# Routed experts: the second product over 128 + 48 rows in place of 88 + 88

### What does this kernel compute?

```python
def body(acc, ew):
    w13_e, w2_e, e = ew
    coef = jnp.sum(jnp.where(topk_ids == e, topk_w, 0.0), axis=-1)
    h = _silu_and_mul(x @ w13_e.T)
    acc = acc + (h @ w2_e.T).astype(jnp.float32) * coef[:, None]
    return (acc, None)
...
x = x + 0.5 * _L0_ffn_ref(_layernorm(x, axis=-1), ...)
x = x + _L0_attn_ref(_layernorm(x, axis=-1), ...)
x = x + 0.5 * _L0_ffn_ref(_layernorm(x, axis=-1), ...)
```

### What was edited?

The hidden values are transposed in pieces of 128 channels: channels 0 to 127, and a second window of 128 channels that places channels 128 to 175 on rows 0 to 47 (even tiles) or 64 to 111 (odd tiles). The second product runs over 128 rows for each tile; at every odd tile the 48-row parts of two tiles follow, on rows 0 to 47 and on rows 64 to 111, each into its own bank. ScalarE copies the last 48 rows of the expert's second weights into `w2r` for each tile, at the rows where the tile's part stands. `w2` is loaded as 128 rows and twice 48 rows. VectorE copies two tiles' results in one instruction. `hT` has four buffers in place of two.

```diff
-HK = I // 2
+HR = I - P
...
+        HT = 4
...
-        hid = part([P, 2, I])
-        hT = part([HK, 2, 2 * P])
+        hid = part([P, 2, 2 * P])
+        hT = part([P, HT, 2 * P])
+        w2r = part([P, 2, E])
...
                     for c in range(2):
-                        m = t.transpose(bank[4 + h][0:HK, c * P:(c + 1) * P], hid[:, h, c * HK:(c + 1) * HK], ident[:, :])
+                        first = c * (P - h * P // 2)
+                        m = t.transpose(bank[4 + h][:, c * P:(c + 1) * P], hid[:, h, first:first + P], ident[:, :])
                     m.then_inc(s["r_tr"], 1)
                 if has(2):
                     h = r % 2
                     need(t, s["r_hT"], o + i - 1 + AHEAD)
                     need(t, s["r_ys"], o + i - 1)
-                    for c in range(2):
-                        m = t.matmul(bank[6 + h][:, 0:E], hT[:, h, c * P:(c + 1) * P],
-                                     w2[0:HK, c, bass.ds(expert[r - 2] * E, E)], start=(c == 0), stop=(c == 1))
-                    m.then_inc(s["r_down"], 1)
+                    t.matmul(bank[6 + h][:, 0:E], hT[:, (r - 2) % HT, 0:P], w2[:, 0, bass.ds(expert[r - 2] * E, E)],
+                             start=True, stop=False, skip_group_check=True)
+                    if h:
+                        need(t, s["wr"], o + i - 1)
+                        for h in range(2):
+                            rows = slice(h * P // 2, h * P // 2 + HR)
+                            m = t.matmul(bank[6 + h][:, 0:E], hT[rows, (r - 3 + h) % HT, P:2 * P], w2r[rows, (r - 3) // 2 % 2, :],
+                                         start=False, stop=True, skip_group_check=True)
+                        m.then_inc(s["r_down"], 2)
...
                 if has(1):
                     h = (r - 1) % 2
                     need(a, s["r_tr"], o + i + AHEAD)
-                    need(a, s["r_down"], o + i)
-                    a.activation(hT[:, h, :], bank[4 + h][0:HK, 0:2 * P], ACT.Copy).then_inc(s["r_hT"], 1)
+                    need(a, s["r_down"], o + i - 2)
+                    a.activation(hT[:, (r - 1) % HT, :], bank[4 + h][:, 0:2 * P], ACT.Copy).then_inc(s["r_hT"], 1)
+                    rows = slice(h * P // 2, h * P // 2 + HR)
+                    e = expert_of(a, i - 1)
+                    need(a, s["r_down"], o + i - 1 - h)
+                    a.activation(w2r[rows, (r - 1) // 2 % 2, :], w2[rows, 1, bass.ds(e * E, E)], ACT.Copy).then_inc(s["wr"], 1)
...
-                if has(2):
+                if r % 2 and has(2):
                     need(v, s["r_down"], o + i - 1 + AHEAD)
-                    v.wait_ge(st[(r - 2) % RING], 16 * (L * STORES + RING + n * (UNROLL // RING) + (r - 2) // RING))
-                    v.tensor_copy(ys[:, (r - 2) % RING, :], bank[6 + r % 2][:, 0:E]).then_inc(s["r_ys"], 1)
+                    q = (r - 3) % RING
+                    for k in range(2):
+                        v.wait_ge(st[q + k], 16 * (L * STORES + RING + n * (UNROLL // RING) + (r - 3) // RING))
+                    v.tensor_copy(ys[:, q:q + 2, :], banks[:, 6 * 512:].rearrange("p (k e) -> p k e", k=2)[:, :, 0:E]).then_inc(s["r_ys"], 2)
...
-                sp.dma_start(w2[0:HK, :, :], d["w2"].rearrange("(k p) n -> p k n", p=HK)).then_inc(s_w["expert"], 16)
+                sp.dma_start(w2[:, 0, :], d["w2"][0:P, :]).then_inc(s_w["expert"], 16)
+                for first in (0, P // 2):
+                    sp.dma_start(w2[first:first + HR, 1, :], d["w2"][P:I, :]).then_inc(s_w["expert"], 16)
```

More of the change, by code:

```diff
@@ L168, in build @@
         mo = sems("mo", "stats aggr veps rstd xn xt xnT logits lg gate member rank rk slots rc1 rc2 "
-                  "tc vals valsT ready ex wc cchain rk0 u_up u_act u_hid u_down u_acc comb pad got0 got1 got2 got3 weighed "
+                  "tc vals valsT ready wr ex wc cchain rk0 u_up u_act u_hid u_down u_acc comb pad got0 got1 got2 got3 weighed "
                   "ld0 ld1 ld2 ld3 r_tx r_idx r_xT r_up r_act r_hid r_tr r_hT r_down r_ys")
@@ L705, in step @@
                     need(a, s["r_tr"], o + i + AHEAD)
-                    need(a, s["r_down"], o + i)
-                    a.activation(hT[:, h, :], bank[4 + h][0:HK, 0:2 * P], ACT.Copy).then_inc(s["r_hT"], 1)
+                    need(a, s["r_down"], o + i - 2)
[4 more added lines that the diff above has]
+                    a.activation(w2r[rows, (r - 1) // 2 % 2, :], w2[rows, 1, bass.ds(e * E, E)], ACT.Copy).then_inc(s["wr"], 1)
             need(a, s["u_hid"], (L * B + EARLY) * NC)
+            a.wait_ge(s_w["expert"], 64 * (L + 1))
+            need(a, s["ready"], L + 1)
             copy_x(0, 0)
@@ L724, in step @@
                     need(v, s["r_tr"], o + i + 1)
-                    v.tensor_tensor(hid[:, r % 2, :], sg[:, r % 2, :], bank[2 + r % 2][:, I:2 * I], ALU.mult).then_inc(s["r_hid"], 1)
-                if has(2):
+                    v.tensor_tensor(hid[:, r % 2, 0:I], sg[:, r % 2, :], bank[2 + r % 2][:, I:2 * I], ALU.mult).then_inc(s["r_hid"], 1)
+                if r % 2 and has(2):
                     need(v, s["r_down"], o + i - 1 + AHEAD)
-                    v.wait_ge(st[(r - 2) % RING], 16 * (L * STORES + RING + n * (UNROLL // RING) + (r - 2) // RING))
-                    v.tensor_copy(ys[:, (r - 2) % RING, :], bank[6 + r % 2][:, 0:E]).then_inc(s["r_ys"], 1)
+                    q = (r - 3) % RING
+                    for k in range(2):
+                        v.wait_ge(st[q + k], 16 * (L * STORES + RING + n * (UNROLL // RING) + (r - 3) // RING))
+                    v.tensor_copy(ys[:, q:q + 2, :], banks[:, 6 * 512:].rearrange("p (k e) -> p k e", k=2)[:, :, 0:E]).then_inc(s["r_ys"], 2)
             need(v, s["ready"], L + 1)
@@ L797, in moe_tensor @@
                 shared_tensor(t, L, si)
-            t.wait_ge(s_w["expert"], 32 * (L + 1))
+            t.wait_ge(s_w["expert"], 64 * (L + 1))
             need(t, mo["ready"], L + 1)
```

### What did one profiled run look like?

The page is one execution under the profiler, slowest core; times in us unless marked ns, Lnnn a source line. Parts: engine busy times, 40 slices in busy tenths (PEclk is TensorE's granted clock), DMA queues, the critical chain, the costliest instruction groups (busy, mean ns, idle before and its releaser), DMA issues. The chain is left out here.

```text
span 2292.4 us, 39606 instructions
## 1 busy us (share of the span) xinstructions
PE 2049.9 (89%) x10172; PEld 1329.1 (58%) x10173; DVE 1190.0 (52%) x3444; ACT 920.9 (40%) x2097; POOL 712.0 (31%) x828
## 2 busy tenths in 40 slices
PE   6999999999896699999997989999999998677767
PEld 4556777777553245555554555677777755556655
DVE  4542333333576577777764544333333366565664
ACT  1112333333473266666654111333333365344343
POOL 4776333333303111111100677533333300111010
PEclk9999999999997599999999999999999998887887
DMA  9523333333362433333321622333333353000000
GB/s 311 190 105 123 104 105 107 104 104 104 109 184 73 144 109 102 104 102 104 108 85 45 224 105 108 122 105 106 105 102 106 97 175 119 0 10 10 19 10 28
DMA packets 122859, 239.32 MB, mean 104 GB/s; under 512 B 21526, under 2 KB 88470, under 8 KB 120342
## 3 DMA queue, kind: packets, MB, share of 16 engines
q1 hardware_dynamic: 94102, 159.70, 23.2%
q0 software_dynamic: 27648, 77.89, 9.1%
q10 hardware_dynamic: 992, 0.27, 0.1%
HBM read 127.95 MB, written 109.45 MB: 104 GB/s over the span
## 5 line engine op out<-in xcount | busy, mean ns | idle before, releaser
L774 POOL DMA_INDIRECT choices_out<-work x288 | 276.1, 959 | 464.4 <-DVE work L729 454.9
L659 PE MATMUL bank<-w,work 128*128 x1152 | 391.6, 462 | 0.0
L676 PE MATMUL bank<-w,work 88*128 x1152 | 296.1, 379 | 0.0
L1306 DVE TENSOR_REDUCE work<-bank 128x1 f32<-128x384 f32 (+3 forms) x352 | 220.7, 637 | 113.1 <-PE bank L1048 112.4
L1219 ACT ACTIVATE work<-bank 128x512 f32<-128x512 f32 (+1 forms) x352 | 192.7, 555 | 161.9 <-PE bank L1080 158.7
L659 PEld LDWEIGHTS bank<-w,work 128*128 128x128 f32 x1152 | 195.8, 190 | 64.7
L343 PE MATMUL bank<-work,w 128*128 128x512 f32 x440 | 206.3, 620 | 1.5 <-ACT work L408 0.8
L693 ACT ACTIVATE work<-bank 128x256 f32<-128x256 f32 x288 | 110.3, 383 | 240.9 <-PE bank L642 222.1
L676 PEld LDWEIGHTS bank<-w,work 88*128 88x128 f32 x1152 | 195.6, 190 | 15.8
L358 PE MATMUL bank<-ws,work 128*128 128x256 f32 (+1 forms) x768 | 195.4, 400 | 6.3 <-DVE work L606 6.3
L725 DVE TENSOR_TENSOR work<-work,bank 128x176 f32<-128x176 f32 x288 | 97.1, 337 | 186.1 <-ACT work L702 185.4
(11 more groups left out here) (238 smaller groups left out, 3432.2 us busy)
## 6 DMA issues: line engine op xcount, KB each, us to landing
work<-slots_in SPq DMA_DIRECT2D x288, 136.0 KB, 2.2
work<-choices_out SPq DMA_DIRECT2D x64, 512.0 KB, 4.1
pieces<-work SPq DMA_DIRECT2D x96, 256.0 KB, 3.7
w<-pieces SPq DMA_DIRECT2D x64, 384.0 KB
w<-in_w SPq DMA_DIRECT2D x2, 5632.0 KB
w<-in_w SPq DMA_DIRECT2D x2, 2816.0 KB
choices_out<-work POOLq DMA_INDIRECT x288
X<-in_L_attn_x SPq DMA_DIRECT2D x8, 512.0 KB, 9.7
```

The costliest lines, as they stand in the source:

```text
L659: m = t.matmul(bank[2 + r % 2][:, 0:2 * I], xT[:, r % 2, k * P:(k + 1) * P], w13[:, k, bass.ds(expert[r] * (2 * I), 2 * I)], start=(k == 0 ...
L676: m = t.matmul(bank[6 + h][:, 0:E], hT[:, h, c * P:(c + 1) * P], w2[0:HK, c, bass.ds(expert[r - 2] * E, E)], start=(c == 0), stop=(c == 1))
L774: g.indirect_dma_start(YT[:, :], bass.IndirectOffsetOnAxis(yidx[:, (r - 2) % UNROLL:(r - 2) % UNROLL + 1], 0), ys[:, q, :], None).then_inc ...
L1306: v.tensor_reduce(nmx[:, n, hs[0]:hs[0] + len(hs)], max_bank(m, r)[:, 0:len(hs) * w].rearrange("p (h k) -> p h k", k=w), AX_X, ALU.max, ne ...
```

### How fast was the old version?

| what | before |
|---|---|
| time, median of 3 runs | 2290.24 us (2287.91 to 2294.9) |
| profiled execution's own time | 2294.27 us |
| its span in the profile | 2292.4 us |
| PE (TensorE matmul) busy in the span | 2049.9 us, 89% |
| PE busy from 300 to 400 us (routed loop) | 98.18 us, granted clock 1.00 |
| PEld (weight load) busy from 300 to 400 us | 71.14 us |
| VectorE busy from 300 to 400 us | 35.50 us |
| ScalarE busy from 300 to 400 us | 38.19 us |
| GpSimd busy from 300 to 400 us | 37.39 us |

### What was predicted before the run?

TensorE was taken to bound the kernel. Three slots of 0.2175 us plus 0.37 for the shape change less 0.87 gave 0.15 us more per pair, 22 us over 144 pairs: 2312 us, between 2280 and 2345.

### Faster or slower?

Run time stayed within half a per cent, up by 0.43%.

The changed kernel takes 2301.65 us (2298.16 to 2303.93) against 2290.79 us (2287.46 to 2294.9) for the kernel before, nine runs each: 10.9 us more, a ratio of 1.0043 with a 95% interval of 1.0032 to 1.0053. It is slower, as forecast, but by half of the 22 us forecast. The profiled spans are 2300.7 and 2292.4 us.

What follows compares the result with a forecast made beforehand.

Steps and rivals of the forecast that it cites:

- direction: Whole kernel: slower than the kernel before, chance 0.67; faster 0.15, within 0.3% 0.18.
- TensorE sets the pace, and ScalarE's copy and register load fit into idle time: Loop, 300 to 400 us: TensorE busy 98 of 100 us, ScalarE 38; only TensorE time counts, added ScalarE work costs nothing.
- Three slots for the four 48-row instructions of a pair: Second product's 48-row parts: partial overlap, three slots of 0.2175 us in place of four, saving 0.2175 us per pair.
- The order by tiles: 48-row parts, issued two per tile: only one tile's second instruction can run beside the other's first, giving three slots.
- 0.37 us for going in and out of the other shape, between 128-row and 48-row products: Second product, once per pair: changing the array's shape drains TensorE, 0.37 us, taken from the shared experts' second product.
- The sum: Per pair of tiles: 3 x 0.2175 + 0.37 - 0.87 = 0.15 us more; 22 us over 144 pairs.
- full overlap of the halves and a slightly faster kernel: 48-row parts in two slots per pair: 0.065 us less per pair, 9 us in all, 2281 us; chance of faster 0.15.

### Why was the prediction wrong in size, and right in direction by luck?

The main cause of the 10.9 us is the turn of the loop, which the prediction did not look at. ScalarE copies an expert's 48 rows of weights late in a step, and TensorE's queue waits for that copy ahead of the last products of the loop's body. The array itself loses nothing there, for it still works on the products queued before. But the queue comes to the loop's branch later, and the branch and the reading of three experts' numbers take it about 3 us before the first matmul of the next body. Less of that is hidden: 1.27 us of a turn are seen as idle time in place of 0.62, at 34 places (32 branches and two entries into the loop), and TensorE's idle time there rose from 14.7 to 39.0 us. Of the 0.65 us, 0.48 are lead that the queue lost: the array's work reached 1.80 us behind the branch in place of 2.28. The other 0.17 are a longer way from the branch to the first matmul, 3.07 us in place of 2.90. Two runs show that the wait is the main cause. With the copy made one step earlier, and nothing else changed, the idle time fell to 22.4 us and the kernel took 2286.92 us, where the kernel before took 2292.13 us beside it. With only the copy and the wait added to the kernel before, and its products left as they were, the kernel took 2305.59 us, 13.5 us more.

The terms, in the order of the prediction:

- *TensorE sets the pace, and ScalarE's copy and register load fit into idle time.* The first half held. The second is the step that failed most, for the sum put this term at nothing: the copy, 0.415 us each, did fit into ScalarE's idle time, but the wait for it made the queue's branch later, and TensorE's idle time at the turns rose by 24.3 us. An engine with idle time still sets when its result is there, and a queue that waits for it stops running ahead, even though the array behind that queue has work.
- *Three slots for the four 48-row instructions of a pair.* Wrong: they take two. Four of them last 0.70 us together; with both parts on the same rows they last 1.13 us, 0.43 more, and that kernel took 2333.79 us, 46.9 us more than the same kernel (both with the copy made one step earlier) with the parts in two halves. The changed kernel's trace shows two starting together at 258.67 us and the other two at about 258.98. The order by tiles, from which the prediction argued for three slots, did not hold them apart. The Trainium skill, "TensorEngine Tiling (Array Packing)", section Tiling Modes, says that different tiles can run weight loads and matmuls in parallel; the trace agrees, with four weight loads in 0.30 us.
- *0.37 us for going in and out of the other shape, between 128-row and 48-row products.* Right. A pair takes 4.89 us; its transposes and first products take 2 x 1.62 and its 128-row products 0.87 us, which leaves 0.78 us for the 48-row parts. Less two slots, 0.435, that is 0.345 us.
- *The sum.* The prediction had 0.15 us more per pair, 22 us in all; measured are 0.09 us less, 13 us over 144 pairs. Against it stand 34 x (1.27 - 0.62) = 22 us at the turns. That makes an estimate of 9 us more, against 8.3 us between the two profiled spans and 10.9 us between the medians. So the sum missed twice, by 35 us too much in the body and by 22 us too little at the turns, and the two errors cancel in part.

The rival that the prediction named, full overlap of the halves and a slightly faster kernel, at 2281 us, was thus right about the products; the turn made the kernel slower all the same. The direction came out right for a reason that the prediction did not have.

What stays open: with the copy early, 0.75 us of a turn are still seen, against 0.62 before. The trace puts this on the queue's own way and not on the array: work reached 2.27 us behind the branch, as before (2.28), but from the branch to the first matmul the queue took 3.02 us in place of 2.90, and one of its three register loads took 0.415 us where the others took about 0.30. In the changed kernel, with 3.07 us, one took 0.471. Why these loads take longer is not shown.

### What carries over to other kernels?

In a loop, ask of each new wait not only whether the array stands still for it, but also when the queue gets past it: whatever the queue must do at the turn (branch, register loads) is hidden only by work already queued. Let a wait's producer run a full step ahead wherever there are buffers for it. When a trace puts idle time to "issue", look for the queue's own instructions, branch and register loads, and set their times beside the ends of the instructions that it waited for.

### What did the runs show of the hardware that was not expected?

- TensorE's queue was up to 2.28 us ahead of the array at the branch, and needed 2.9 to 3.1 us from the branch to the first matmul of the next body. Each of three experts' numbers took 0.7 to 0.9 us of it (loads at 272.7, 273.5 and 274.4 us, the first matmul at 275.26), though the load itself mostly takes 0.30 us.
- A semaphore wait ahead of a product held back the branch behind it as well: at all 32 branches, it started 0.06 us after a copy's end in the changed kernel, and 0.16 us after it in the kernel before with the copy and the wait alone. The Trainium skill, "Perfetto Trace Analysis", section "Tensor Engine Instruction (MATMUL, LD_WEIGHTS)", lets such an instruction stand in a wait queue while the sequencer goes on; the 0.06 us, behind a wait that stands on a weight load, do not look like that. The 0.16 us say nothing on it, for there the wait stands on a register instruction of the queue itself.
- Two f32 products over 48 rows, in different halves of the array and into different banks, take the time of one, though they are issued one behind the other: four instructions last 0.70 us so, and 1.13 us with both products on the same rows.
